# Graph layer: scores with four 32-row windows per half-pass and four halves of gathered rows

## The diff under test

The edges of a half are placed so that column 4j+g holds part j of group g, and a group is 256 consecutive edges. Each group has a window of its own of 32 rows of `proj_t`, held in 32 partitions; the four one-hot products of columns 4j to 4j+3 use 32 rows of the array each, and are issued one after the other ahead of the four products with the identity. The broadcast of the destinations is 256 floats a partition instead of 1024. The window comes with four transfers of 32 rows, each after a register load of its base, instead of one of 128 rows. Four halves of gathered rows stand in SBUF. `tables` of half k-1 runs in the step in which that of half k ran, between the two groups of columns. VectorE builds the one-hots earlier in a step. The zeros for `moe_in` are written in the message pass, the last 2,048 rows after its last loads; those for `acc` are spread over the whole score pass. In the set-up the minima and maxima are taken by group, which adds small instructions on VectorE and TensorE.

```diff
+    RING = 4
+    GROUPS_W = 4
+    GROUP_ROWS = P // GROUPS_W
+    GROUP_EDGES = HALF * P // GROUPS_W
...
                     def fetch(k, r):
                         hold(g, s_idx, k + 1, s_held)
-                        hold(g, s_kst[h], 8 * (k - h), s_held)
+                        hold(g, s_kst[r], 4 * (k - r), s_held)
                         for u in range(HALF):
                             if u % GATHERS == 0:
-                                hold(g, s_z, HALF * (k - 2) + u + GATHERS, s_held)
+                                hold(g, s_z, HALF * (k - RING) + u + GATHERS, s_held)
...
-                            pe.matmul(psum[:, Z_BANK[u % 4], 0:ZW], hot_T[h][:, u * P:(u + 1) * P], t_win[:, h, :], start=True, stop=False)
-                            pe.matmul(psum[:, Z_BANK[u % 4], 0:ZW], ident[:, :], source_rows(h, u, ZW), start=False, stop=True).then_inc(s_z, 1)
+                        for q in range(GROUPS_W):
+                            rows_q = slice(q * GROUP_ROWS, (q + 1) * GROUP_ROWS)
+                            wait(pe, s_sc, HALF * k + first + q - 3)
+                            pe.matmul(psum[:, Z_BANK[q], 0:ZW], hot_T[h][rows_q, j * P:(j + 1) * P], t_win[rows_q, h, :], start=True, stop=False,
+                                      tile_position=(q * GROUP_ROWS, 0))
+                        for q in range(GROUPS_W):
+                            u = first + q
                             if u % GATHERS == 0:
-                                wait(pe, s_in[h][u // GATHERS], 8 * GATHERS * (k - h) + 16 * GATHERS)
+                                wait(pe, s_in[r][u // GATHERS], 4 * GATHERS * (k - r) + 16 * GATHERS)
+                            pe.matmul(psum[:, Z_BANK[q], 0:ZW], ident[:, :], source_rows(r, u, ZW), start=False, stop=True).then_inc(s_z, 1)
...
-                    def step(k, h):
-                        sum_z(k + 1, 1 - h, 0, 2)
+                    def step(k, j):
+                        h = j % 2
+                        sum_z(k + 1, 1 - h, (j + 1) % RING, 0)
                         spread(k, h)
-                        sum_z(k + 1, 1 - h, 2, HALF)
-                        tables(k, h)
+                        if not (isinstance(k, int) and k == 0):
+                            tables(k - 1, 1 - h)
+                        sum_z(k + 1, 1 - h, (j + 1) % RING, 1)
...
-                        v.tensor_scalar(hot_T[h], dst_row[h], win_base[:, span(k, 1)], row_id[:, :], ALU.subtract, ALU.is_equal).then_inc(s_hotT, 1)
+                        v.tensor_scalar(hot_T[h], dst_row[h], group_id[:, span(k, 1)], None, ALU.is_equal).then_inc(s_hotT, 1)
...
-                        base = sp.value_load(win_nodes[0:1, span(k, 1)], min_val=0, max_val=NP)
-                        sp.dma_start(t_win[:, h, :], proj_t[bass.ds(base, P), :]).then_inc(s_tw[h], 16)
+                        for q in range(GROUPS_W):
+                            base = sp.value_load(group_base[0:1, span(GROUPS_W * k + q, 1)], min_val=0, max_val=NP)
+                            sp.dma_start(t_win[q * GROUP_ROWS:(q + 1) * GROUP_ROWS, h, :], proj_t[bass.ds(base, GROUP_ROWS), :]).then_inc(s_tw[h], 16)
...
-                            clear(moe_in[span((2 * i + h) * P, P), :])
...
+                        clear(moe_in[span(i * P, P), :])
                     for h in range(2):
                         kept(HALVES - 2 + h, h)
                     load_x(NT - 2)
+                    clear(moe_in[0:P, :])
+                    clear(moe_in[(PASSES - 1) * P:NE * SLOTS, :])
+                    sp.wait_ge(s_mz, 16 * PASSES)
```

More of the change, by code:

```diff
@@ L427, in _ @@
[L427 to L430, removed]
+                by_half = dst_f[:, 0:ET].rearrange("p (k j g) -> p k j g", g=GROUPS_W, j=HALF // GROUPS_W).rearrange("p k j g -> p g k j")
@@ L439, in _ @@
[L439 to L441 removed]
+                dve.done(v.tensor_copy(group_base.rearrange("p (k g) -> p g k", g=GROUPS_W), bases[0:1, 0:GROUPS_W, :]))
+                for q in range(GROUPS_W):
+                    rows_q = slice(q * GROUP_ROWS, (q + 1) * GROUP_ROWS)
+                    dve.done(v.tensor_scalar(group_id[rows_q, 0:HALVES], bases[rows_q, q, :], row_in_group[rows_q, :], None, ALU.add))
@@ L598, in graph_transformer_kernel @@
         m = Arena()
-        w_idx = [m.take(HALF).bitcast(I32) for _ in range(2)]
-        wide_w = m.take(2, KEEP, ZW + D)
-        thin_w = m.take(2, max(1, HALF - KEEP), ZW)
+        taken = [(m.take(KEEP, ZW + D), m.take(HALF - KEEP, ZW) if KEEP < HALF else None) for _ in range(RING - 1)]
+        w_idx = [m.take(HALF).bitcast(I32) for _ in range(RING)]
+        attn_w = m.take(ZW)
+        m = Arena(x_all[:, :, :].rearrange("p t c -> p (t c)"), NT * D)
+        taken.append((m.take(KEEP, ZW + D), m.take(HALF - KEEP, ZW) if KEEP < HALF else None))
         t_win = m.take(2, ZW)
         dot_w = m.take(4, ZW)
[L604 to L607, removed]
+        dst_row = [m.take(GROUP_EDGES) for _ in range(2)]
+        hot_T = [m.take(GROUP_EDGES) for _ in range(2)]
         lo_w = [m.take(HALF, P) for _ in range(2)]
@@ L617, in graph_transformer_kernel @@
         GATHERS = 4
-        s_in = [[s_zin[HALF * h + g] for g in range(HALF // GATHERS)] for h in range(2)]
+        s_in = [[s_zin[(HALF // GATHERS) * r + g] for g in range(HALF // GATHERS)] for r in range(RING)]
         s_tw, s_dstr = s_zin1[0:2], s_zin1[2:4]
@@ L625, in graph_transformer_kernel, with source_rows @@
         s_path2, s_last2 = sem("path_steps2"), sem("last_steps2")
-        s_kst = [sem(f"kept_stored{i}") for i in range(2)]
-        def source_rows(h, u, n):
-            return wide_w[:, h, u, 0:n] if u < KEEP else thin_w[:, h, u - KEEP, :]
+        s_kst = [sem(f"kept_stored{i}") for i in range(RING)]
+        def source_rows(r, u, n):
+            return taken[r][0][:, u, 0:n] if u < KEEP else taken[r][1][:, u - KEEP, :]
+        FIRST_STEPS = 2
+        STEP_PASSES = (HALVES - 2 - FIRST_STEPS) // RING - 1
+        LAST_STEP = FIRST_STEPS + RING * STEP_PASSES
         with nc.Block() as block:
@@ L763, in tables @@
                         mm.then_inc(s_tab, 1)
-                    def step(k, h):
-                        sum_z(k + 1, 1 - h, 0, 2)
+                    def step(k, j):
+                        h = j % 2
+                        sum_z(k + 1, 1 - h, (j + 1) % RING, 0)
                         spread(k, h)
-                        sum_z(k + 1, 1 - h, 2, HALF)
-                        tables(k, h)
[L771 to L777, removed]
+                        if not (isinstance(k, int) and k == 0):
+                            tables(k - 1, 1 - h)
+                        sum_z(k + 1, 1 - h, (j + 1) % RING, 1)
+                    sum_z(0, 0, 0, 0)
+                    sum_z(0, 0, 0, 1)
+                    for k in range(FIRST_STEPS):
+                        step(k, k)
+                    with pe.Fori(0, STEP_PASSES) as i:
+                        for j in range(RING):
+                            step(RING * i + FIRST_STEPS + j, FIRST_STEPS + j)
+                    for k in range(LAST_STEP, HALVES - 1):
+                        step(k, k % RING)
                     spread(HALVES - 1, 1)
+                    tables(HALVES - 2, 0)
                     tables(HALVES - 1, 1)
@@ L854, in merge, with step @@
                                                op1=ALU.add).then_inc(s_tread, 1)
-                    def step(k, h, first=False, ending=False):
+                    def step(k, j, first=False, ending=False):
+                        h = j % 2
+                        wait(v, s_ex2, k)
                         for u in range(HALF):
                             weighted_sum(k + 1, 1 - h, u)
-                            if u == 1:
+                            if u == 1 and not ending:
+                                hot(k + 2, h)
+                            if u == 4:
                                 running_max(k, h)
-                            if u == 3:
-                                if not ending:
-                                    hot(k + 2, h)
-                                if not first:
-                                    merge(k - 1, 1 - h)
-                            if u == 5:
+                            if u == 5 and not first:
+                                merge(k - 1, 1 - h)
+                            if u == 6:
                                 one_hots(k + 1, 1 - h)
                         half_top(k + 1, 1 - h)
-                        if not ending:
-                            indices(k + 3, 1 - h)
+                        if not isinstance(k, int) or k + 1 + RING < HALVES:
+                            indices(k + 1 + RING, (j + 1) % RING)
                         wait(v, s_nm, k + 1)
@@ L876, in _ @@
                     dve.then(v.tensor_scalar(attn_w, attn[:, :], 1.0 - SLOPE, None, ALU.mult))
-                    indices(0, 0)
-                    indices(1, 1)
+                    for k in range(RING):
+                        indices(k, k)
```

(106 more changed lines are left out.)

119 lines of the change are left out of this document (74 added, 45 removed).

## The program it belongs to

```python
proj_s = feature @ W_s.T
proj_t = feature @ W_t.T
z = proj_s[src] + proj_t[dst]
z = jnp.where(z >= 0, z, NEG_SLOPE * z)
e = (z @ W_attn.T)[:, 0]
m = jax.ops.segment_max(e, src, num_segments=n)
e_exp = jnp.exp(e - m[src])
denom = jax.ops.segment_sum(e_exp, src, num_segments=n)
alpha = e_exp / denom[src]
msg = feature[src] * alpha[:, None]
agg = jax.ops.segment_sum(msg, dst, num_segments=n)
return agg @ W_fc.T + b_fc
```

## Baseline

| what | value |
|---|---|
| median of 3 runs | 3073.0 us (3061.34 to 3075.07) |
| the profiled execution, time / span | 3075.46 / 3073.6 us |
| score pass, first to last start of a gather | 253.3 to 1415.7 us |
| gathers of the score pass (POOL, L644) | 784, 809.1 us busy (mean 1032 ns), 604.9 us idle before them |
| products with one-hots (PE, L749) | 1568 instructions, mean 420 ns |
| products with the identity (PE, L750) | 1568 instructions, mean 409 ns |
| PE idle before L749, waiting for gathers | 207.4 us |
| the score on VectorE (L827) | 784, mean 424 ns; 478.3 us idle before them, 472.0 of it on PE |
| one-hots of the window (DVE, L823), from 600 to 1400 us | 68, mean 845 ns |
| gathers started from 800 to 1000 us | 136, so 17 halves in 200 us |

### Its profile

How to read it: one execution, slowest core, us unless ns; L and a number is a source line. 1 busy time by engine, 2 the same in 40 slices (tenths; PEclk the granted TensorE clock), 3 DMA queues, 4 the chain that set the end, 5 groups by cost and what they waited for, 6 DMA issues and landing times. The chain is left out here.

```text
span 3073.6 us, 49628 instructions
## 1 busy us (share of the span) xinstructions
PE 2409.7 (78%) x10777; PEld 1877.5 (61%) x10777; DVE 1576.1 (51%) x6405; ACT 645.0 (21%) x2062; POOL 1507.1 (49%) x1433
## 2 busy tenths in 40 slices
PE   1985888888888887886899899998858159999940
PEld 1554777777777776775666677666647136667630
DVE  4445555566555655553677777777765100000037
ACT  1760121122121221111111111111115011221200
POOL 0005666677676676663676777777631510000036
PEclk9997899999999999997899999999996579999975
DMA  5336887788877777775677777777620132211113
GB/s 157 128 119 213 255 256 244 242 265 270 256 240 231 234 234 229 225 225 133 180 194 199 193 191 197 196 194 194 161 65 19 68 116 72 88 58 63 56 60 121
DMA packets 332663, 525.62 MB, mean 171 GB/s; under 512 B 43078, under 2 KB 245520, under 8 KB 332496
## 3 DMA queue, kind: packets, MB, share of 16 engines
q1 hardware_dynamic: 244816, 292.67, 29.8%
q0 software_dynamic: 87808, 232.50, 27.1%
HBM read 403.84 MB, written 121.18 MB: 171 GB/s over the span
## 5 line engine op out<-in xcount | busy, mean ns | idle before, releaser
L644 POOL DMA_INDIRECT pool_mem<-node_tab,pool_mem x784 | 809.1, 1032 | 604.9 <-DVE pool_mem L818 265.3
L749 PE MATMUL psum<-pool_mem,x_all 128*128 128x258 f32 x1568 | 526.3, 420 | 207.6 <-DMA pool_mem<-node_tab,pool_mem 207.4
L827 DVE SCALAR_TENSOR_TENSOR pool_mem<-psum,pool_mem 128x258 f32<-128x258 f32 x784 | 324.3, 424 | 478.3 <-PE psum L750 472.0
L750 PE MATMUL psum<-pool_mem,ident 128*128 128x258 f32 x1568 | 509.9, 409 | 0.0
L1143 POOL DMA_INDIRECT pool_mem<-node_tab,pool_mem x392 | 380.2, 970 | 232.5 <-issue 155.2
L749 PEld LDWEIGHTS psum<-pool_mem,x_all 128*128 128x128 f32 x1568 | 304.2, 207 | 271.0 <-issue 219.6
L1304 PE MATMUL psum<-pool_mem 128*128 128x256 f32 x1568 | 399.3, 411 | 69.5 <-DVE pool_mem L1433 69.4
L1304 PEld LDWEIGHTS psum<-pool_mem 128*128 128x128 f32 x1568 | 312.8, 205 | 125.5 <-DVE pool_mem L1433 78.3
L750 PEld LDWEIGHTS psum<-pool_mem,ident 128*128 128x128 f32 x1568 | 324.4, 207 | 56.1
L1973 POOL DMA_INDIRECT pool_mem<-moe_out,slot_in x49 | 76.3, 1558 | 507.7 <-PEq L1966 493.1
L1946 DVE TENSOR_TENSOR pool_mem<-psum,xn_all 128x256 f32<-128x256 f32 x64 | 27.2, 424 | 525.4 <-PE psum L1911 525.4
(11 more groups left out here) (226 smaller groups left out, 2835.5 us busy)
## 6 DMA issues: line engine op xcount, KB each, us to landing
x_all<-edge_rows SPq DMA_DIRECT2D x98, 512.0 KB
kept_rows<-pool_mem SPq DMA_DIRECT2D x98, 512.0 KB
pool_mem<-kept_rows SPq DMA_DIRECT2D x98, 512.0 KB, 4.2
pool_mem<-edge_rows SPq DMA_DIRECT2D x98, 256.0 KB, 4.5
pool_mem<-node_tab,pool_mem POOLq DMA_INDIRECT x1176
pool_mem<-in_L_ffn_w_dram SPq DMA_DIRECT2D x16, 1024.0 KB, 7.4
node_tab<-pool_mem SPq DMA_DIRECT2D x49, 258.0 KB, 2.5
pool_mem<-proj_t SPq DMA_DIRECT2D x98, 129.0 KB
```

The source lines that it names most:

```text
L644: g.indirect_dma_start(source_rows(h, u, ZW + D), None, node_tab, bass.IndirectOffsetOnAxis(ap=w_idx[h][:, u:u + 1], axis=0)).then_inc(s_i ...
L749: pe.matmul(psum[:, Z_BANK[u % 4], 0:ZW], hot_T[h][:, u * P:(u + 1) * P], t_win[:, h, :], start=True, stop=False)
L750: pe.matmul(psum[:, Z_BANK[u % 4], 0:ZW], ident[:, :], source_rows(h, u, ZW), start=False, stop=True).then_inc(s_z, 1)
L827: v.scalar_tensor_tensor(out=dot_w[:, u % 4, :], in0=psum[:, Z_BANK[u % 4], 0:ZW], scalar=0.0, in1=attn_w, op0=ALU.max, op1=ALU.mult, accu ...
```

## Timing with the edit

The kernel now needs 2.7% more time.

The kernel became slower: 3157.07 us (3135.44 to 3197.03, 10 runs) against 3072.17 us (3057.59 to 3085.64, 10 runs), a ratio of 1.0271 with a 95% interval of 1.0234 to 1.0308. The ratio compares only executions within 1.5% of each kernel's fastest. The profiled execution took 3180.37 us, with a span of 3178.5 us.

What follows compares the result with a forecast made beforehand. The prediction took POOL, with its gathers, to set the score pass's pace alone. From 3073 us it took 110 for POOL's idle time and 15 for faster gathers, added 8 for set-up and zeros: about 2955 us, range 2905 to 3005.

Steps and rivals of the forecast that it cites:

- PE needs about 7 us and is never the last: Score pass: with one-hot products cut from 3.5 to 0.9 us, PE needs about 7 us a half, never the last.
- the shorter one-hots and the later tables: Score pass: shorter one-hots on VectorE and tables a half later take waits off PE, already in POOL's 117 us.
- The way to a slower kernel: Score pass: emptier PE's clock falls to 0.50, 7 us become about 13 a half, about 3180 us; slower 0.07.
- POOL sets the pace alone: Score pass: with four halves of buffers POOL runs ahead; eight gathers with issue take at least 10.06 us a half.
- POOL's idle time beyond start and issue: POOL's 604.9 us idle, less 253.3 before the first gather and 235 of issue: 117 us to win.
- idle time of POOL: Score pass: POOL's winnable idle time is 117 us, of which the forecast took off 110 us.
- mean gather: Gathers at the median instead of 1.032 us could save 59 us; 15 counted, for the smaller broadcast of destinations.
- set-up and the stages behind the score pass: Outside the score pass: longer set-up and last zeros of moe_in in the message pass, estimated to cost 8 us.
- Eight one-hot products in 0.9 us: PE in a half: four bands side by side bring eight one-hot products from 3.5 us to 0.9 us.

## Looking back

### Why the prediction was wrong

**The main cause of the measured outcome.** The four bands (the one-hot products on 32 rows of the array each) must all have a free PSUM bank before the first of the four identity products can go, and the fourth bank is freed by VectorE's last score of a half, which stands behind two one-hot instructions of 1.22 and 0.57 us. So once a half TensorE needs 3.6 us for four bands that take 0.64 us when the banks are free (1.5 us of it shows as idle time). Behind that wait its clock falls (granted 0.50 from 1366.60 to 1371.36 us, with 3.81 us for four identity products in place of 2.01): in 75 of 96 halves the identity products that follow took longer than at the full rate. TensorE and VectorE now take turns on one chain, so the slower products lengthen the half: it is 12.7 us on average, where the chain at the full rate is 10.2 us. The number that shows it: with four useless products put into that wait, and nothing else changed, the granted clock went from 0.72 to 1.00, the slow halves from 75 to 1 of 96, and the kernel from 3157 to 2924 us. The same products put elsewhere in the half left the wait; the clock fell behind it in 90 of 94 halves, and the kernel took 3265 us. Taking the one-hots out of the way of the last score gave a clock of 0.88 and 2965 us.

**"PE needs about 7 us and is never the last": this step failed.** It added up PE's work at the full rate, and that sum was right: where the clock of the kernel after was full, PE worked 7.2 us a half. But it put PE's waiting at nothing. The trace shows 3.0 us of it in a half, on a chain through VectorE of 10.20 us; that is as long as eight gathers, with no slack. At the clock that was granted the chain took 12.7 us on average and was the last. The prediction had counted the shorter one-hots and the later tables as taking waits off PE; it did not go through which bank each of the four bands needs when they are issued together, and what VectorE does ahead of freeing it. The changed code shows that: `wait(pe, s_sc, HALF * k + first + q - 3)` for q = 3, ahead of all identity products, and on VectorE `one_hots` between the last two scores of a half.

**The way to a slower kernel was named, priced at 3180 us and given 0.07.** The time came out there (3157 us). The prediction had the clock fall to 0.50 if PE became emptier. The trace of the kernel before shows what 0.50 does to a product, and not what brings it: in the window of the earlier trace rows, sixteen instructions of 128x49 (L1311, at 1455.31 us, behind 12.64 us of idle time) take 3.65 us, where sixteen of this size (L762) take 1.88 us at 805.63. At that ratio of 1.94, 7 us become 13.6. That an emptier PE gets this clock was the author's estimate. It was half right: it was the clock, and with less work it was lower in the one run that took work away (the kernel before without its one-hot products: from 0.91 to 0.80, with 349.8 us of waiting for gathers in place of 207.4). But how empty PE is does not settle it. Where four products a half were added beside the wait, the clock still fell behind it in 90 of 94 halves; the mean rose only to 0.88. In the two halves shown the full rate was back at the extra products, 5.45 us after the start of the slow identity products (800.68 to 806.13, 814.26 to 819.71); in the kernel after it was back 5.54 us after it in one half (604.00 to 609.54) and 12.36 us in the next (616.28 to 628.64). And with the one-hots moved on VectorE, PE had the same work in a half of 10.54 us, no shorter than the 10.20 us of the kernel after at the full rate, and kept 0.88 in place of 0.72. Nor does PE's busy time tell: by the records it rose to 178 of 200 us, with products that last longer (3.81 us for four in place of 2.01). Single waits say little: the kernel before passed one of 3.2 us for a gather, up to 825.3 us, in a stretch (820 to 840 us) granted 1.00.

**POOL sets the pace alone: right where PE's clock held.** With the wait filled and the clock at 1.00, POOL's idle time beyond start and issue is 1 us in place of 117 us. Four buffers do what was forecast of them: with the bands undone and the four buffers kept the kernel took 2954 us in the middle one of three executions (a fourth, at a clock of 0.638, took 3739 us).

**The sizes.** With the wait filled and the clock at 1.00 the sum can be checked: idle time of POOL -116 us (forecast -110); mean gather 0.970 in place of 1.032 us, so -49 us (forecast -15); set-up and the stages behind the score pass +20 us (forecast +8 for set-up and the last zeros; 8.4 us lie ahead of the first maximum, the other 11.9 behind the last one, and they were not taken apart): 3073.6 - 145 = 2929 us against a measured span of 2926.3 us. The largest term was right, the one for faster gathers came out at a third of what was measured, the one for set-up and zeros at less than half, and these two misses partly cancel.

**Eight one-hot products in 0.9 us, side by side in four bands: nearly right where the banks are free.** A group of four that finds its banks free takes 0.64 us to the start of the identity products, where four products one by one took 4 x 0.43 = 1.7 us; that is 1.28 us for the eight, 1.7 / 0.64 = 2.7 times as fast. No row of the kernel before shows the prediction's 0.9 us, a quarter of 3.5 us; it was an estimate. Inside these 0.64 us the weight load of the identity products stands idle for 0.34 us ("issue"). What that time is, no run here shows.

### What to carry to other kernels

Before a batch of products is put in front of others in the program of one engine, list the buffer that each needs and what the other engine does before it frees the last of them: an engine with less work can be given a wait that it did not have. Read such a wait from the starts of what stands ahead of it and behind it: a row that holds several products runs on while they wait one by one, and the idle time printed here was half of the true one (1.49 of 3.0 us). Where TensorE waits in every round of a loop, price its work at both rates that the traces show (here 2.01 us for four identity products, and 3.81 us at a granted clock of 0.50); if the sum at the slow rate is over the pace of the engine that should set it, move the releaser forward (here 2965 us in place of 3157), or fill the wait (2924 us). Here filling helped only in the wait itself: beside it, the same products cost 3265 - 2924 = 341 us more.

### What the runs showed of the hardware

- More work made the kernel faster: 392 products, four of them in 1.90 us, in a wait: 233 us off the time, clock 0.72 to 1.00.
- With a recorded idle time of about 1.5 us a half, inside 3.6 us in which PE did 0.64 us of work, the clock was 0.72. But from 1300 to 1360 us the kernel after went through six halves at 1.00 with the same wait in each (1.49 or 1.50 us). What decides when it falls is not settled here. Behind such a wait the products were slower in 75 of 96 halves of the kernel after, and in 90 of 94 with the products beside the wait; there, in the two halves shown, the full rate was back 5.45 us after the start of the slow products.
- A high busy share of TensorE was no sign of a full clock: 178 of 200 us at 0.72, against 169 of 200 us at 0.91 in the same window of the kernel before, which has more work to do.
- The mean gather was 0.970 us with the wait filled, 1.020 us with the one-hots moved and 1.013 us with the bands undone, at a median of 0.96 us in all three. The smaller broadcast of the destinations does not explain it, since the first two share it; it was not followed further.
